# Grouped attentions: value products with exchanged operands, heads scaled after they are transposed

**Profile.** One profiled execution on the slowest core, in us unless ns is written; L12 is line 12 of the kernel. 1 busy time (PEld: TensorE's weight loads), 2 busy tenths in 40 slices (PEclk: granted clock), 3 DMA queues, 4 the chain that ended last, 5 costly groups with the idle time before them and its releaser, 6 DMA issues. The chain is left out here.

```text
span 2008.7 us, 28493 instructions
## 1 busy us (share of the span) xinstructions
PE 1794.8 (89%) x10249; PEld 1230.8 (61%) x10260; DVE 1199.9 (60%) x2536; ACT 791.3 (39%) x1585; POOL 233.1 (12%) x244
## 2 busy tenths in 40 slices
PE   5899999999999999995688883779999999998998
PEld 3455557866875884883455552546757667576555
DVE  4533256657657657666767776776666566664422
ACT  2211154345336336334665664634343343432110
POOL 1022221003003003002100002710000000000112
PEclk9899999999999999997899997989999999998999
DMA  6043020000000000002100003030000000000210
GB/s 244 20 147 129 27 75 1 1 11 1 1 1 11 1 1 1 1 1 95 62 14 12 2 2 145 13 109 11 1 11 1 10 3 1 1 1 1 59 45 34
DMA packets 21771, 65.61 MB, mean 33 GB/s; under 512 B 2960, under 2 KB 6000, under 8 KB 19200
## 3 DMA queue, kind: packets, MB, share of 16 engines
q1 hardware_dynamic: 21632, 63.79, 9.0%
HBM read 62.43 MB, written 1.34 MB: 32 GB/s over the span
## 5 line engine op out<-in xcount | busy, mean ns | idle before, releaser
L686 ACT ACTIVATE l1x_probs<-l1x_ps_s,l1x_small 128x640 f32<-128x640 f32 (+1 forms) x128 | 120.1, 939 | 282.0 <-DVE l1x_small L536 282.0
L534 DVE TENSOR_REDUCE l1x_small<-l1x_ps_s 128x1 f32<-128x640 f32 (+1 forms) x128 | 114.0, 891 | 111.0 <-PE l1x_ps_s L767 111.0
L790 PE MATMUL l1x_ps_o<-l1x_v,l1x_probsT 128*128 128x128 f32 x1408 | 177.9, 275 | 0.0
L686 ACT ACTIVATE l3x_probs<-l3x_masked,l3x_small 128x512 f32<-128x512 f32 x128 | 92.7, 725 | 198.9 <-DVE l3x_small L541 198.9
L790 PEld LDWEIGHTS l1x_ps_o<-l1x_v,l1x_probsT 128*128 128x128 f32 x1408 | 167.5, 192 | 1.4 <-issue 1.4
L541 DVE CUSTOM_DVE_ANT_0 l3x_masked<-l3x_ps_s,weights 128x512 f32<-128x512 f32 x128 | 88.2, 692 | 80.0 <-PE l3x_ps_s L764 80.0
L790 PE MATMUL l3x_ps_o<-l3x_v,l3x_probsT 128*128 128x128 f32 x1024 | 136.0, 276 | 0.0
L764 PE MATMUL l1x_ps_s<-l1x_kT,l1x_qT 128*128 128x512 f32 x256 | 134.5, 608 | 0.0
L764 PE MATMUL l3x_ps_s<-l3x_kT,l3x_qT 128*128 128x512 f32 x256 | 131.8, 597 | 0.0
L790 PEld LDWEIGHTS l3x_ps_o<-l3x_v,l3x_probsT 128*128 128x128 f32 x1024 | 124.6, 192 | 1.5 <-issue 1.4
L1181 PE MATMUL l0f_ps_u<-l0f_xnT,weights 128*128 128x512 f32 (+1 forms) x272 | 124.5, 603 | 0.0
(11 more groups left out here) (412 smaller groups left out, 3472.1 us busy)
## 6 DMA issues: line engine op xcount, KB each, us to landing
l0f_gate<-l0f_gate_rows SPq DMA_DIRECT2D x32, 256.0 KB
weights<-in_ctxT SPq DMA_DIRECT2D x10, 512.0 KB, 4.1
weights<-in_l0f_d SPq DMA_DIRECT2D x1, 2176.0 KB, 23.5
weights<-in_l0f_g SPq DMA_DIRECT2D x1, 2112.0 KB, 15.4
weights<-in_l0f_u SPq DMA_DIRECT2D x1, 2112.0 KB, 19.8
l0x_ctxT<-in_ctxT SPq DMA_DIRECT2D x4, 512.0 KB, 9.0
l0x_ctx<-in_ctx SPq DMA_DIRECT2D x4, 512.0 KB, 9.7
weights<-in_l1x_wq SPq DMA_DIRECT2D x1, 2048.0 KB, 8.5
```

The source lines that it names most:

```text
L534: c = link(nc.vector.tensor_reduce(negmax[:, u:u + 1], ps_s[:, u % 2, 0:keys(j)], AX_X, ALU.max, negate=True))
L686: nc.scalar.activation(probs[:, u % 2, 0:keys(j)], src, ACT.Exp, bias=negmax[:, u:u + 1], scale=query_rs(u) if rope else -1.0, accum_out=r ...
L790: last = nc.tensor.matmul(ps_o[:, h, :], probsT[:, u % 2, k, :], v[:, k, g * HD:(g + 1) * HD], start=(k == 0), stop=(k == n - 1))
```

**Old kernel.**

| | before |
|---|---|
| time, median of 3 runs | 2010.87 us (2009.54 to 2013.14) |
| the profiled execution's own time / its span | 2010.51 us / 2008.7 us |
| PE busy in the span | 1794.8 us, 89% |
| DVE / ACT / POOL busy | 1199.9 / 791.3 / 233.1 us |
| mean granted TensorE clock | 0.963 of full speed |
| unit stages of `l1x`, of `l3x` | from 315.0 to 919 us, from 1377.6 to 1842 us |
| one group of four units in `l3x` (scores at 1524.84 to scores at 1535.80) | 10.96 us |
| one group in `l1x` (output added at 497.72, next at 511.67) | 13.95 us |
| DMA queues, share of 16 engines | 9.0% |

**Computes.**

```python
scores = jnp.einsum('blhd,bmhd->bhlm', q, k_full) * scale + mask
probs = jax.nn.softmax(scores, axis=-1)
out = jnp.einsum('bhlm,bmhd->blhd', probs, v_full)
out = out.reshape(B, L, NUM_HEADS * HEAD_DIM)
return out @ wo
```

**Patch.** The value products take `v` as the left operand and the transposed probabilities as the right one, so `ps_o` holds the heads transposed (head channels on partitions, rows along the free axis) and not yet divided. ScalarE copies the bank to `rawT`. The inverse of a row's sum is then needed along the free axis on all partitions: VectorE inverts the sums at the group's end, SyncE's queue stores the 512 numbers in memory in transposed order (4-byte pieces) and reads them back spread over 128 partitions into `rinv_all`, and VectorE multiplies `rawT` by them into `headsT` four units later. The output follows one unit after that. The last group of the last batch keeps the old order of operands, the multiply from PSUM and the transposes. The interleaved projection steps go from 4 to 6, and the step of the row transposes from 4 to 6.

```diff
@@ -377,13 +377,15 @@
         raw, squares = sb("raw", [P, 3, REP, HD]), sb("squares", [P, 2, REP, HD])
         unit, turned = sb("unit", [P, 2, REP, HD]), sb("turned", [P, 2, REP, HD]) if rope else None
         probs, probsT = sb("probs", [P, 2, KT * P]), sb("probsT", [P, 2, KT, P])
-        heads, headsT = sb("heads", [P, 2, REP, HD]), sb("headsT", [P, 2, REP, P])
+        rawT, headsT = sb("rawT", [P, 2, REP, P]), sb("headsT", [P, 2, REP, P])
+        rinv_all = sb("rinv_all", [P, 2, P * REP])
         kT = sb("kT", [P, NKV, KT * P])
         v = sb("v", [P, KT, NKV * HD])
         qT = sb("qT", [P, TB, NH, P])
         NU = TB * NKV
         U = TB * NH
         NG = U // REP
+        rinv_rows = nc.dram_tensor(f"{name}_rinv", (B * NG, P * REP), F32, kind="Internal").ap()
         ss = sb("ss", [P, KT + NU, REP])
         rs = sb("rs", [P, KT + NU, REP])
         negmax = sb("negmax", [P, U])
@@ -395,12 +397,12 @@
...
@@ -413,7 +415,7 @@
         at_norm = {m: i for i, m in norm.items()}
         turns = [m for m in at_norm if rope and (projections[at_norm[m]][0] == "q" or projections[at_norm[m]][1] >= KM)]
         NP, NM, NT = len(projections), len(norm), len(turns)
-        TURN_AT, LEAD = 4, 4
+        TURN_AT, LEAD, SCALE_AT = 6, 6, 8
 
         def bank(i):
 
@@ -551,15 +553,28 @@
                 src = ps_t[:, 0:n * P] if rope else ps_t[:, u % 2 * 512:u % 2 * 512 + M]
                 nc.vector.tensor_copy(probsT[:, u % 2, 0:n, :].rearrange("p k q -> p (k q)"), src).then_inc(probsT_ready, 1)
 
+            def invert_sums(b, n):
+                lo, hi = n * REP, (n + 1) * REP
+                dve.wait_ge(probs_ready, b * U + hi)
+                if b:
+                    dve.wait_ge(rinv_stored, 16 * ((b - 1) * NG + n + 1))
+                nc.vector.reciprocal(rinv[:, lo:hi], rsum[:, lo:hi]).then_inc(rinv_ready, 1)
+
             def normalise_heads(b, n):
-                lo, hi = n * REP, (n + 1) * REP
-                dve.wait_ge(av_done, b * U + hi)
-                c = link(nc.vector.reciprocal(rinv[:, lo:hi], rsum[:, lo:hi]))
-                dve.wait_ge(dve_chain, c)
-                if b * NG + n >= 2:
-                    dve.wait_ge(headsT_psum, b * NG + n - 1)
-                nc.vector.tensor_tensor(heads[:, n % 2], ps_o[:],
-                                        rinv[:, lo:hi].unsqueeze(2).broadcast_to([P, REP, HD]), ALU.mult).then_inc(heads_ready, 1)
+                x = b * NG + n
+                dve.wait_ge(rawT_ready, x + 1)
+                dve.wait_ge(rinv_spread, 16 * (x + 1))
+                if x >= 2:
+                    dve.wait_ge(y_ready, x - 1)
+                nc.vector.tensor_tensor(headsT[:, n % 2], rawT[:, n % 2], rinv_all[:, n % 2].rearrange("p (h q) -> p h q", h=REP),
+                                        ALU.mult).then_inc(headsT_ready, 1)
+
+            def normalise_last():
+                n = NG - 1
+                dve.wait_ge(av_done, B * U)
+                dve.wait_ge(rinv_ready, B * NG)
+                nc.vector.tensor_tensor(rawT[:, n % 2], ps_o[:], rinv[:, n * REP:].unsqueeze(2).broadcast_to([P, REP, HD]),
+                                        ALU.mult).then_inc(rawT_ready, 1)
 
             def add_output(b, n):
                 dve.wait_ge(y_ready, b * NG + n + 1)
@@ -573,10 +588,17 @@
                     maximum(b, u)
                 if 1 <= u <= U:
                     take_probsT(b, u - 1)
-                if u >= 5 and (u - 5) % REP == 0 and (u - 5) // REP < NG:
-                    normalise_heads(b, (u - 5) // REP)
-                if u >= 7 and (u - 7) % REP == 0:
-                    add_output(b, (u - 7) // REP)
+                last = b == B - 1 and u >= U
+                if u >= SCALE_AT and (u - SCALE_AT) % REP == 0 and not (last and (u - SCALE_AT) // REP == NG - 1):
+                    normalise_heads(b, (u - SCALE_AT) // REP)
+                if u and u % REP == 0 and u // REP <= NG:
+                    invert_sums(b, u // REP - 1)
+                if last and u == U + 1:
+                    normalise_last()
+                if u > SCALE_AT and (u - SCALE_AT - 1) % REP == 0 and (not last or u < U + 5):
+                    add_output(b, (u - SCALE_AT - 1) // REP)
+                if last and u == U + 2:
+                    add_output(b, NG - 1)
 
             normalise_rows(0)
             for b in range(B):
@@ -685,12 +707,17 @@
                     src = ps_s[:, u % 2, 0:keys(j)] if rope else masked[:, u % 2]
                     nc.scalar.activation(probs[:, u % 2, 0:keys(j)], src, ACT.Exp, bias=negmax[:, u:u + 1],
                                          scale=query_rs(u) if rope else -1.0, accum_out=rsum[:, u:u + 1]).then_inc(probs_ready, 1)
-                if u >= 6 and (u - 6) % REP == 0:
-                    n = b * NG + (u - 6) // REP
-                    act.wait_ge(headsT_psum, n + 1)
-                    if n >= 2:
-                        act.wait_ge(y_ready, n - 1)
-                    nc.scalar.copy(headsT[:, n % 2].rearrange("p h q -> p (h q)"), ps_m[:]).then_inc(headsT_ready, 1)
+                if u >= 5 and (u - 5) % REP == 0 and (u - 5) // REP < NG - (b == B - 1):
+                    n = (u - 5) // REP
+                    x = b * NG + n
+                    act.wait_ge(av_done, b * U + (n + 1) * REP)
+                    if x >= 2:
+                        act.wait_ge(headsT_ready, x - 1)
+                    nc.scalar.copy(rawT[:, n % 2], ps_o[:]).then_inc(rawT_ready, 1)
+                if b == B - 1 and u == U + 1:
+                    act.wait_ge(lastT_psum, 1)
+                    act.wait_ge(y_ready, B * NG - 2)
+                    nc.scalar.copy(headsT[:, (NG - 1) % 2].rearrange("p h q -> p (h q)"), ps_t[:, 512:1024]).then_inc(headsT_ready, 1)
 
             for b in range(B):
                 for i in range(LEAD if b else 0, NP + 3):
@@ -784,24 +811,30 @@
                 x = b * U + u
                 pe.wait_ge(probsT_ready, x + 1)
                 if h == 0 and x >= REP:
-                    pe.wait_ge(heads_ready, x // REP)
+                    pe.wait_ge(rawT_ready, x // REP)
                 n = keys(j) // P
                 for k in range(n):
-                    last = nc.tensor.matmul(ps_o[:, h, :], probsT[:, u % 2, k, :], v[:, k, g * HD:(g + 1) * HD],
-                                            start=(k == 0), stop=(k == n - 1))
+                    left, right = v[:, k, g * HD:(g + 1) * HD], probsT[:, u % 2, k, :]
+                    if x >= B * U - REP:
+                        left, right = right, left
+                    last = nc.tensor.matmul(ps_o[:, h, :], left, right, start=(k == 0), stop=(k == n - 1))
                 last.then_inc(av_done, 1)
 
-            def transpose_heads(b, n):
+            def transpose_last():
+
+                pe.wait_ge(rawT_ready, B * NG)
+                pe.wait_ge(probsT_ready, B * U)
+                for h in range(REP):
+                    last = nc.tensor.transpose(ps_t[:, 512 + h * P:512 + (h + 1) * P], rawT[:, (NG - 1) % 2, h, :], ident[:])
+                last.then_inc(lastT_psum, 1)
+
+            def output(b, n):
                 x = b * NG + n
-                pe.wait_ge(heads_ready, x + 1)
+                pe.wait_ge(headsT_ready, x + 1)
                 if x:
                     pe.wait_ge(y_added, x)
-                for h in range(REP):
-                    last = nc.tensor.transpose(ps_m[:, h * P:(h + 1) * P], heads[:, n % 2, h, :], ident[:])
-                last.then_inc(headsT_psum, 1)
-
-            def output(b, n):
-                pe.wait_ge(headsT_ready, b * NG + n + 1)
+                if n == 0:
+                    pe.wait_ge(xnT_ready, b + 1)
                 g = n // TB
                 for h in range(REP):
                     last = nc.tensor.matmul(ps_m[:, 0:D], headsT[:, n % 2, h, :], wo[:, g * REP + h, :],
@@ -825,10 +858,12 @@
                     transpose_probs(b, u - 1)
                 if 2 <= u < U + 2:
                     values(b, u - 2)
-                if u >= 6 and (u - 6) % REP == 0:
-                    transpose_heads(b, (u - 6) // REP)
-                if u >= 7 and (u - 7) % REP == 0:
-                    output(b, (u - 7) // REP)
+                last = b == B - 1 and u >= U
+                if u > SCALE_AT and (u - SCALE_AT - 1) % REP == 0 and (not last or u < U + 5):
+                    output(b, (u - SCALE_AT - 1) // REP)
+                if last and u == U + 2:
+                    transpose_last()
+                    output(b, NG - 1)
 
             for b in range(B):
                 for i in range(LEAD if b else 0, NP + 3):
@@ -844,9 +879,18 @@
         def _(sp):
             clear_semaphores(sp, previous)
             shared_in["prefetch"](sp)
-            for b in range(1, B):
-                sp.wait_ge(proj_ready, (b - 1) * NP + 2 * KM)
-                sp.dma_start(ctxT[:], w["ctxT1"][:, :, b, :]).then_inc(ctx_loaded, 16)
+            for b in range(B):
```

(15 more changed lines are left out.)

**Estimate beforehand.** It took TensorE's work to bound both grouped attentions. From 2010.9 us it took off 28 us for the removed transposes and added 2 us for later row transposes and last outputs: 1985 us, range 1978 to 1999.

**Outcome.** The edit cost 5.1% of the run time.

The changed kernel takes 2113.24 us (median of 4 runs, 2111.72 to 2115.88) against 2010.72 us before (4 runs): ratio 1.051, 95% interval 1.0494 to 1.0525. It is 5% slower. The profiled execution took 2115.88 us, with a span of 2114.1 us.

The account below looks back on a forecast made before the run.

Parts of the forecast that it names:

- What bounds the attentions: In the two grouped attentions TensorE runs almost without a gap, so the time is the sum of its work.
- what the removed transposes are worth: Four head transposes go in 31 of 32 groups per attention; 62 times 0.44 to 0.47 us saves 27 to 29 us.
- Exchanged operands: In both attentions the value products keep their number and 128x128 shape with left and right swapped; no cost was charged.
- the copy and the multiply trading places: VectorE's 512-wide multiply moves to SBUF, three units later; ScalarE's 512-wide copy empties the heads; no new wait expected.
- the later row transposes: Row transposes two steps on, with the later last outputs of a batch, may return 1 to 3 us in all.
- The trip of the inverse sums fits into its window: Store and spread through memory take 6 to 9 us, inside about one group, some 10.5 us in the context attention.
- the surcharge for 4-byte pieces: Time allowed for the scattered store above 5.4 us measured elsewhere in the kernel, within 6 to 9 us for store and spread.
- the rival: A trip of about 12 us holds VectorE; some 2 us in 28 context groups, 2038 us; slower by over 0.2%: 0.10.

**Why the prediction was wrong.**

The main cause: the store of 512 sums in 4-byte pieces landed 8.4 us after its issue, so the trip of the inverse sums through memory took 13.2 us where the context attention had a window of 9.9 us, and as each trip starts behind VectorE's wait for the last one, every group took about 13.85 us instead of 10.50.

**What bounds the attentions, and what the removed transposes are worth: right.** The prediction said that TensorE's work sets the time and that 62 sets of four transposes at 0.44 to 0.47 us give 27 to 29 us. With all of the change but the trip through memory, the kernel took 1983.79 us against 2012.59, 28.8 us less, and a context group took 10.50 us in place of 10.96.

**Exchanged operands, the copy and the multiply trading places, the later row transposes: right.** The value products take 275 ns, 276 before. The gain of 28.8 us (25 to 31 us by its interval) is what the transposes alone were said to be worth, so nothing that can be told from noise is left for all of these together; the prediction had charged 1 to 3 us for the later steps.

**The trip of the inverse sums fits into its window: this step failed, and it is the main cause.** The prediction put store and spread at 6 to 9 us against a window of 10.5 us. From inversion to multiply the trip took 13.25 us in one period of the timeline, 13.2 us on average in the context attention, and the window is 9.9 us, as the kernel without the trip shows. The term that was mis-sized is the surcharge for 4-byte pieces. The starting point was sound: a store and a spread of whole rows elsewhere in the kernel had reached their reader in 5.4 us, and with 16-byte pieces this trip measures about the same, 1.4 us for the store's landing and 3.9 to 4.0 us for the spread's. On top of it I allowed 0.6 to 3.6 us for the pieces; they cost 7.0 us, a landing of 8.4 us against 1.4. With 128 pieces of 16 bytes in place of 512 of 4 bytes and nothing else changed but the stride of the read, the kernel took 1985.79 us, against 2113.24. The page "DMA: Bandwidth & Descriptors" of the Trainium skill has the rule for it in "Rules for kernel authors": a last dimension that is not contiguous is cut into one descriptor for each element, and should be rearranged. The trace agrees in the count: with 16-byte pieces there are 384 packets fewer per store, 512 less 128. Whether their number alone counts, or also that the 4-byte pieces of one row lie 512 bytes apart in memory, was not separated.

**What lateness costs: the rival had the mechanism, but less than half the price.** The prediction's way to a slower kernel was a trip of about 12 us, some 2 us lost in each of 28 context groups and 2038 us. That the late multiply holds VectorE and the next maximum is what happened; that the next trip also starts late was not said. VectorE works in order: while it waits before the multiply, the next maximum waits too, then the exponential, then TensorE (in one period VectorE waited 4.49 us, ScalarE 5.64 us and TensorE 3.06 us). And because the next inversion stands behind the same multiply, a late trip starts the next trip late. The lateness is not made up in a later group, and the group's period becomes the trip plus the 0.61 us from the multiply to the next inversion: 13.85 us on average. That is 3.35 us over the 10.50 us that the work takes. The context attention is longer by 120.5 us than without the trip. Of these, 90 us are the 27 distances between multiplies within the four batches; 19 us lie in the three changes of batch, 7 us ahead of the first multiply and 4 us behind the last, for none of which the rival had a term. With the inversion at the head of VectorE's step, ahead of the wait, the time fell to 2058.11 us in one run and the mean distance to 12.2 us, although the trip itself grew to 16.4 us (median). So where the trip starts in VectorE's order is a part of the price.

**The causal attention.** Its groups take longer: the multiplies of a batch come every 14.31 us on average before and every 13.56 us without the trip. The trip of 13.4 us on average nearly fits there: the multiply waited 33.7 us in all, in 27 of 31 cases, and TensorE only 10.2 us for it. But with the 0.61 us behind it the loop is just longer than the work, and the mean distance became 13.97 us. The stage lost 15.2 us against the kernel without the trip (659.3 against 644.1 us), a little more than its gain of 12.8 us.

**The clock.** TensorE's granted clock in the context attention fell from 1.00 to 0.93, and its busy time there was 521.4 us against 490.2 before, with fewer matmuls. This goes with the waits. After the wait of 3.06 us that ended at 1605.56, the eight output matmuls took 2.56 us and the next scores 1.91 us, where 1.90 and 1.02 us stood before. The first row is a stretch of time within them (window, its length, busy time of PE, PEld, DVE, ACT and POOL, granted clock, DMA share, GB/s), the second the output matmuls of a group before:

```profile
1608.00:1610.00 2.00, 2.00 (x5) 0.86 (x4) 0.56 (x2) 0.00 (x0) 0.00 (x0) 0.50 0.00 0
```

```profile
1527.03 1.90 PE L807 MATMUL l3x_ps_m<-weights,l3x_headsT 128*128 128x256 f32 x8
```

The granted clock is 0.50 there, the lower of the two levels, 1.2 GHz. After the next wait, of 1.42 us, the output matmuls took 2.00 us and the scores 1.02. Without the trip the clock in this stage was 0.99:

```profile
1333.00:1825.00 492.00, 471.29 (x2506) 330.70 (x2505) 313.54 (x708) 195.63 (x482) 0.00 (x0) 0.99 0.03 9
```

Within a batch the slow matmuls did not lengthen the loop: the period of 13.86 us from 1604.81 to 1618.67 holds such a stretch, and it ends with a multiply that waited 2.85 us for the trip. The page "TensorE: Matmul & The Clock Gate" of the Trainium skill tells under "HAM oscillation" of a like pattern, a matmul loop that waits for DMA and drops to half clock each time. This trace agrees in the pattern, with a granted clock of 0.93 in the stage; here TensorE waits for VectorE, which waits for the DMA, and not every wait is followed by the lower level.

**What to carry to other kernels.**

A result that leaves the chip's core and comes back on a pipeline's fixed step is a loop with a latency. Compare that latency, from the operation that starts it to the one that uses it, with the room that the schedule leaves between the two at its fastest (9.9 us here, of a period of 10.50), and look at whether the next trip starts behind the wait for this one: if so, lateness sets the period and is not absorbed.

Price a small transfer by its pieces and not by its bytes: 2 KB in 512 pieces landed in 8.4 us and the same 2 KB in 128 pieces in 1.4 us. When one side must be strided, put the stride on the engine that reads the copy, if it has room; here that cost VectorE 0.4 us per group, and the kernel took 1985.79 us in place of 2113.24, 127 us less.

**What the runs showed of the hardware.**

- Storing 512 floats from 128 partitions: 512 pieces of 4 bytes landed 8.4 us after the issue (8.0 to 10.5), 128 pieces of 16 bytes 1.4 us (1.4 to 3.4). An estimate from these two points is 18 ns for each further piece (7.0 us for 384).
- With the inversion moved ahead of VectorE's wait, the same store held up the next issue on its queue for 10.1 us on average in the context attention (31 stores, 8.2 to 11.7), against 8.8 us in the changed kernel (8.0 to 10.6). The cause is open.
- A spread of 2 KB to 128 partitions landed 3.9 to 4.0 us after its issue beside the short store, 4.3 to 4.5 us in the changed kernel (medians of the two attentions).
- VectorE's product of two 128x512 float32 tiles took 0.68 to 0.69 us with both operands contiguous, and 1.10 us with one of them read at a stride of 16 bytes.
